# Another order for the prologue of a graph network kernel: table loads, statistics, root products, block weights

**Profile.** How to read it: one execution, slowest core, us unless ns; L and a number is a source line. 1 busy time by engine, 2 the same in 40 slices (tenths; PEclk the granted TensorE clock), 3 DMA queues, 4 the chain that set the end, 5 groups by cost and what they waited for, 6 DMA issues and landing times.

```text
span 2785.6 us, 49903 instructions
## 1 busy us (share of the span) xinstructions
PE 2248.1 (81%) x13973; PEld 1836.2 (66%) x13973; DVE 1662.6 (60%) x5874; ACT 924.6 (33%) x2613; POOL 2028.8 (73%) x2148
## 2 busy tenths in 40 slices
PE   2888778888767677888888866798888888999997
PEld 1667666777755566666777756576666666677676
DVE  6445555555433445444566655477777777777776
ACT  4222222222211222222333322244444444444443
POOL 2677777777777677777777777577777777777775
PEclk9999999999977899999999988699999999999998
DMA  8211111222232111111222222221111212112113
GB/s 222 65 53 53 53 54 55 60 60 60 59 109 59 49 53 53 53 54 53 58 59 61 59 61 58 50 57 57 56 57 57 57 56 57 57 57 57 56 57 86
DMA packets 111154, 174.49 MB, mean 63 GB/s; under 512 B 38666, under 2 KB 72280, under 8 KB 110922
## 3 DMA queue, kind: packets, MB, share of 16 engines
q0 software_dynamic: 69008, 143.28, 18.3%
q1 hardware_dynamic: 41994, 29.34, 3.7%
HBM read 159.43 MB, written 17.13 MB: 63 GB/s over the span
## 4 chain that ended last, share of the span: by engine, by line
POOL 40%; issue 30%; PE 13%; DMA 9%; DVE 5%; ACT 3%; DVEq 1%; POOLq 1%; ACTq 0%
POOL GT L649 39%; DMA GT<-table_h,STAGE 6%; PE PS L1509 5%; DMA GT<-table_y,STAGE 2%; PE PS L1393 2%; PE PS L1421 2%; PE PS L1475 1%; PE PS L1480 1%; PE PS L1375 1%; DVE OH L961 1%; ACT SS L1208 1%; DVE ACC L899 1%; ACT ARENA L1227 1%; DVE ARENA L1048 0%; DVE HOT_KEY L982 0%
## 5 line engine op out<-in xcount | busy, mean ns | idle before, releaser
L649 POOL DMA_INDIRECT GT<-table_h,STAGE x1344 | 1280.1, 952 | 449.0 <-issue 402.2
L649 POOL DMA_INDIRECT GT<-table_y,STAGE x784 | 739.7, 943 | 261.5 <-issue 228.6
L1393 PE MATMUL PS<-OH,GT 128*128 128x128 f32 x2688 | 566.8, 313 | 302.7 <-DMA GT<-table_h,STAGE 276.4
L1393 PEld LDWEIGHTS PS<-OH,GT 128*128 128x128 f32 x2688 | 420.7, 202 | 428.0 <-DMA GT<-table_h,STAGE 342.0
L899 DVE TENSOR_TENSOR ACC<-ACC,PS 128x32 f32 x1360 | 256.1, 188 | 587.7 <-PE PS L1375 423.6
L1208 ACT ACTIVATE SS<-PS 128x512 f32<-128x512 f32 x336 | 200.7, 597 | 1187.4 <-PE PS L1393 1187.4
L1509 PE MATMUL PS<-OH,ARENA 128*128 128x128 f32 x3136 | 443.8, 301 | 104.0 <-DVE ARENA L1051 104.0
L1509 PEld LDWEIGHTS PS<-OH,ARENA 128*128 128x128 f32 x3136 | 409.7, 211 | 131.6 <-DVE ARENA L1051 130.9
L1271 ACT ACTIVATE GS<-GT,V 128x128 f32<-128x128 f32 x784 | 299.0, 397 | 316.3 <-DMA GT<-table_y,STAGE 315.4
L1375 PE MATMUL PS<-SS,WREL 128*128 128x128 f32 x2704 | 391.5, 292 | 12.6 <-DVE ACC L899 8.4
L961 DVE TENSOR_SCALAR OH<-IOTA,V 128x128 f32<-128x128 f32 x1344 | 377.6, 360 | 26.0 <-PE PS L1393 21.5
(11 more groups left out here) (141 smaller groups left out, 1898.4 us busy)
## 6 DMA issues: line engine op xcount, KB each, us to landing
GT<-table_h,STAGE POOLq DMA_INDIRECT x1344, 2.5
GT<-table_y,STAGE POOLq DMA_INDIRECT x784, 2.5
basis_t<-in_basis SPq DMA_DIRECT2D x1, 4000.0 KB
ARENA<-basis_t SPq DMA_DIRECT2D x200, 20.0 KB
table_h<-ACC SPq DMA_DIRECT2D x23, 128.0 KB
table_y<-TB SPq DMA_DIRECT2D x23, 128.0 KB, 1.8
out_x<-X SPq DMA_DIRECT2D x1, 2944.0 KB
X<-in_x SPq DMA_DIRECT2D x3, 768.0 KB, 12.1
```

The costliest lines, as they stand in the source:

```text
L649: pool.indirect_dma_start(out=GT[:, s * ST_TILES + j, :], out_offset=None, in_=table, in_offset=IDX(ap=STAGE[:, s, j:j + 1], axis=0)).then ...
L1393: last = nc.tensor.matmul(PS[:, B_OUT + s % 2, j * P:(j + 1) * P], rows, OH[:, s % 2, j, :], start=True, stop=True)
```

**Old kernel.**

- time, median of 3 runs: 2793.94 us (2791.95 to 2794.23)
- the profiled execution, its time: 2787.45 us
- the profiled execution, its span: 2785.6 us
- busy: TensorE, GpSimd, VectorE, ScalarE: 2248.1, 2028.8, 1662.6, 924.6 us
- chain that ended last: GpSimd 40%, issue 30%, TensorE 13%, DMA 9%, VectorE 5%

**Task.**

```
h = relu(layernorm(x))
ew = (edge_weight - min) / (max - min + 1e-8)
for W, root, b in layers 1, 2:                 # relu between the two
    m = sum_r (edge_type == r) * (h[src] @ W[r]) * ew
    h = segment_sum(m, dst) + h @ root + b
x = x + h
h = relu(layernorm(x))
w = relu(edge_attr_10 @ fc1 / sqrt(10)) @ fc2 / sqrt(100)
y = blockwise(h, W_l1);  g = y[src]            # 32 scalars and 32 vectors
m = products of w, g and edge_attr_4           # four kinds, 256 columns
x = x + blockwise(h, W_si) + 0.5 * blockwise(segment_sum(m, dst) / 4, W_l2)
```

**Patch.** The tables of destinations, sources and types are loaded by hardware queues (SyncE and ScalarE) as integers into scratch columns and converted by GpSimd, where the software queue converted them on the way. The edge weights go over SyncE's queue behind the rows, the edge attributes behind the block weights. Statistics of groups one and two stand between the span operations, those of groups three and four ahead of the wait for the edge weights. The first root matrix is loaded first, its products use four banks in place of two and four column copies stand between the norms; VectorE copies them out ahead of the keys. The scaling of the block weights stands between layers one and two. Scratch of the general path moves to the other half of ACC.

```diff
@@ gpsimd
-            pool.dma_start(DSTS, d["dst_st"]).then_inc(s_dst, 16)
-            pool.dma_start(V[:, SRC, 0:IN_TILES], d["src"]).then_inc(s_src, 16)
             nc.gpsimd.memset(V[:, :, IN_TILES:ALL_TILES], 0.0).then_inc(s_epad, 1)
...
-            pool.wait_ge(s_x[1], 16)
-            pool.dma_start(V[:, EW, 0:IN_TILES], d["ew"]).then_inc(s_ew, 16)
-            pool.dma_start(V[:, DST, 0:IN_TILES], d["dst"]).then_inc(s_edge, 16)
-            pool.dma_start(V[:, TYP, 0:IN_TILES], d["typ"]).then_inc(s_edge, 16)
-            pool.dma_start(V[:, SH:SH + 4, 0:IN_TILES], d["sh"].rearrange("k p t -> p k t")).then_inc(s_edge, 16)
+            pool.wait_ge(s_dst, 16)
+            nc.gpsimd.tensor_copy(DSTS, DSTSI).then_inc(s_dst, 1)
+            pool.wait_ge(s_src, 16)
+            nc.gpsimd.tensor_copy(V[:, SRC, 0:IN_TILES], SRCI).then_inc(s_src, 1)
+            pool.wait_ge(s_edge, 2 * 16)
+            nc.gpsimd.tensor_copy(V[:, DST, 0:IN_TILES], DSTI).then_inc(s_edge, 1)
+            nc.gpsimd.tensor_copy(V[:, TYP, 0:IN_TILES], TYPI).then_inc(s_edge, 1)
@@ sync
+            sp.dma_start(V[:, EW, 0:IN_TILES], d["ew"]).then_inc(s_ew, 16)
+            sp.dma_start(DSTI, d["dst"]).then_inc(s_edge, 16)
+            sp.dma_start(TYPI, d["typ"]).then_inc(s_edge, 16)
             sp.wait_ge(s_wst, 1)
...
+            sp.dma_start(V[:, SH:SH + 4, 0:IN_TILES], d["sh"].rearrange("k p t -> p k t")).then_inc(s_sh, 16)
             sp.dma_start(basis_t[:, 0:IN_TILES * P], d["basis"]).then_inc(s_basis, 16)
@@ vector
             rows_stats(0)
-            v.wait_ge(s_dst, 16)
-            nc.vector.tensor_reduce(TST[:, 0, :], DSTST, AX.X, ALU.min)
+            v.wait_ge(s_dst, 16 + 1)
+            link(nc.vector.tensor_reduce(TST[:, 0, :], DSTST, AX.X, ALU.min))
+            rows_stats(1)
             link(nc.vector.scalar_tensor_tensor(DSTM, DSTS, float(NO_NODE), DSTS, ALU.is_lt, ALU.mult))
+            rows_stats(2)
             link(nc.vector.reduce_max(TST[:, 1, :], DSTMT, AX.X))
...
-            rows_stats(1)
-            rows_stats(2)
             rows_stats(3)
+            rows_stats(4)
             v.wait_ge(s_ew, 16)
...
-            rows_stats(4)
             v.wait_ge(s_const, 5)
...
-            v.wait_ge(s_src, 16)
-            v.wait_ge(s_edge, 3 * 16)
+            v.wait_ge(s_src, 16 + 1)
+            v.wait_ge(s_edge, 2 * 16 + 2)
+            v.wait_ge(s_root, 2 * 16)
+            root_copies()
...
-            v.wait_ge(s_w, 8 * 16)
-            root_copies()
-
+            v.wait_ge(s_w, 6 * 16)
+            nc.vector.tensor_copy(W0I[:, 2:2 + ALL_STS], W0B[0:1, :])
+            rgcn(0, table_1_stages, 3)
             v.wait_ge(s_bd, 16 * 16)
             nc.vector.tensor_scalar(BD[:, 0:2, :], BD[:, 0:2, :], float(MUL) ** -0.5, None, ALU.mult)
...
-            nc.vector.tensor_copy(W0I[:, 2:2 + ALL_STS], W0B[0:1, :])
-            rgcn(0, table_1_stages, 3)
             v.wait_ge(s_x2, 16)
@@ scalar
+            act.dma_start(DSTSI, d["dst_st"]).then_inc(s_dst, 16)
+            act.dma_start(ROOT[:, 0, :], d["root1"]).then_inc(s_root, 16)
+            act.dma_start(BIAS[:, 0:1], d["b1"].rearrange("(f o) -> f o", o=1)).then_inc(s_root, 16)
+            act.dma_start(SRCI, d["src"]).then_inc(s_src, 16)
...
                 norms(g, half, GROUP_AT[g + 1])
+                if g + 1 < GROUPS:
+                    columns(g)
             nb = bodies(act)
...
-            for i in range(PREP_STEPS):
+            for i in range(GROUPS - 1, PREP_STEPS):
                 columns(i)
@@ tensor
-                    nc.tensor.transpose(PS[:, B_COLS + i % 2, cols(c)], X[:, i * PREP + c, :], IDENT[:, :])
+                    nc.tensor.transpose(PS[:, i % 4, cols(c)], X[:, i * PREP + c, :], IDENT[:, :])
...
-                nc.tensor.matmul(PS[:, B_BASE + i % 2, :], ROOT[:, 0, :], SS[:, i % 2, :],
+                nc.tensor.matmul(PS[:, B_BASE + i % 4, :], ROOT[:, 0, :], SS[:, i % 2, :],
...
             pe.wait_ge(s_const, 5)
-            pe.wait_ge(s_w, 8 * 16)
+            pe.wait_ge(s_root, 2 * 16)
+            transposed_rows(0)
+            for i in range(PREP_STEPS):
+                if i + 1 < PREP_STEPS:
+                    transposed_rows(i + 1)
+                root_product(i)
+            pe.wait_ge(s_w, 6 * 16)
             nb = bodies(pe)
...
-            transposed_rows(0)
-            for i in range(PREP_STEPS):
-                if i + 1 < PREP_STEPS:
-                    transposed_rows(i + 1)
-                root_product(i)
```

More of the change, by code:

```diff
@@ L191, in build @@
         GENI = ARENA[:, 0:FAST_TILES + IOTAS].bitcast(i32)
+        at = FAST_TILES + IOTAS
+        SRCI, DSTI, TYPI = (ARENA[:, at + k * IN_TILES:at + (k + 1) * IN_TILES].bitcast(i32) for k in range(3))
+        DSTSI = ARENA[0:ST_P, at + 3 * IN_TILES:at + 3 * IN_TILES + 2 * ST_EDGES].bitcast(i32).rearrange(
+            "p (k e) -> p k e", k=2)
         LEASTI = GENI[0:1, 0:FAST_TILES]
@@ L233, in build @@
         SOME = 4
-        land = ACC[:, 0, 0:ALL_TILES * SOME].rearrange("p (t f) -> p t f", f=SOME)
+        land = ACC[:, 1, 0:ALL_TILES * SOME].rearrange("p (t f) -> p t f", f=SOME)
         at = 0
@@ L239, in carve @@
             at += n
-            return ACC[:, 0, at - n:at]
+            return ACC[:, 1, at - n:at]
         FILL_TILES = ALL_TILES // 16
@@ L264, in build @@
         s_w = sem("weights_loaded")
+        s_root = sem("first_root_loaded")
+        s_sh = sem("edge_attributes_loaded")
         s_bdz = sem("blocks_zeroed")
@@ L482, in _ @@
                              d[f"W{l + 1}"].rearrange("r i o -> i r o")).then_inc(s_w, 16)
-                sp.dma_start(ROOT[:, l, :], d[f"root{l + 1}"]).then_inc(s_w, 16)
-                sp.dma_start(BIAS[:, l:l + 1], d[f"b{l + 1}"].rearrange("(f o) -> f o", o=1)).then_inc(s_w, 16)
+            sp.dma_start(ROOT[:, 1, :], d["root2"]).then_inc(s_w, 16)
+            sp.dma_start(BIAS[:, 1:2], d["b2"].rearrange("(f o) -> f o", o=1)).then_inc(s_w, 16)
             sp.dma_start(FC1[:, :], d["fc1"]).then_inc(s_w, 16)
@@ L702, in root_copies @@
                     v.wait_ge(r_mm[0], i + 1)
-                    nc.vector.tensor_scalar(ACC[:, 0, step_cols(i)], PS[:, B_BASE + i % 2, :],
+                    nc.vector.tensor_scalar(ACC[:, 0, step_cols(i)], PS[:, B_BASE + i % 4, :],
                                             BIAS[:, 0:1], None, ALU.add).then_inc(r_ev[0], 1)
@@ L774, in glink @@
                     link(ins, g_v)
+                v.wait_ge(s_sh, 16)
                 glink(nc.vector.memset(FILL, 0.0))
@@ L1118, in columns @@
                     act.wait_ge(r_mm[0], i - 1)
-                nc.scalar.activation(SS[:, i % 2, :], PS[:, B_COLS + i % 2, :], ACT.Copy).then_inc(ht_ready[0], 1)
+                nc.scalar.activation(SS[:, i % 2, :], PS[:, i % 4, :], ACT.Copy).then_inc(ht_ready[0], 1)
             def table_copy(n, b):
@@ L1234, in rgcn @@
                 rgcn_loop(act, nb, body, stages, ticks, lambda count, fast: None, head, first)
-            act.wait_ge(s_src, 16)
+            act.wait_ge(s_src, 16 + 1)
+            with act.If(nb < GEN_BODIES):
+                first_stages(0, HEAD_TILES)
+                settle(act)
+            for i in range(GROUPS - 1, PREP_STEPS):
+                columns(i)
             with act.If(nb > FAST_BODIES):
@@ L1240, in _ @@
                 settle(act)
-            with act.If(nb < GEN_BODIES):
-                first_stages(0, HEAD_TILES)
-                settle(act)
-            for i in range(PREP_STEPS):
-                columns(i)
             act.wait_ge(ss_zero[0], 1)
@@ L1275, in conv_body @@
                 return supertile
+            act.wait_ge(s_sh, 16)
             relu(0, 0)
@@ L1304, in transposed_rows @@
                 pe.wait_ge(s_norm[0], (i + 1) * PREP)
-                if i > 1:
-                    pe.wait_ge(ht_ready[0], i - 1)
+                if i > 3:
+                    pe.wait_ge(ht_ready[0], i - 3)
                 for c in range(PREP):
-                    last = nc.tensor.transpose(PS[:, B_COLS + i % 2, cols(c)], X[:, i * PREP + c, :], IDENT[:, :])
+                    last = nc.tensor.transpose(PS[:, i % 4, cols(c)], X[:, i * PREP + c, :], IDENT[:, :])
                 last.then_inc(tp_mm[0], 1)
@@ L1313, in root_product @@
                 pe.wait_ge(ht_ready[0], i + 1)
-                if i > 1:
-                    pe.wait_ge(r_ev[0], i - 1)
-                nc.tensor.matmul(PS[:, B_BASE + i % 2, :], ROOT[:, 0, :], SS[:, i % 2, :],
+                if i > 3:
+                    pe.wait_ge(r_ev[0], i - 3)
+                nc.tensor.matmul(PS[:, B_BASE + i % 4, :], ROOT[:, 0, :], SS[:, i % 2, :],
                                  start=True, stop=True).then_inc(r_mm[0], 1)
```

**Effect.** Change in run time: +0.26%.

The changed kernel takes 2798.95 us (median of 11 runs, 2796.43 to 2800.65) where the kernel before takes 2791.95 us (11 runs beside it, 2787.61 to 2794.23): ratio 1.0026, 95% interval 1.0017 to 1.0035. It is slower, by 7.0 us.

The account below looks back on a forecast made before the run. GpSimd's gathers, 1.29 us each, were taken to pace the loops. A 2.5 us gain to the opening, a count 4 us later or earlier, and 0 to 2 us for moved weights led to 2790 us, range 2779 to 2801.

Parts of the forecast that it names:

- from the late conversion to the body count: Prologue: if the idle time before the first iota stays, conversion ends near 16 us, count 4 us later, loop 2 us late.
- The hopeful branch: Prologue: if the idle time goes with the software-queue transfers, the count comes 4 us earlier and some 6 us are gained.
- The wait for the edge weights: Prologue, before the body count: a wait counted as 11.39 us of the chain, claimed to be removed by the change.
- that the idle time may go: GpSimd, ahead of the first iota: the 9.84 us gap might vanish together with the software-queue transfers.
- From the count to the loop: Prologue, body count to loop opening: about 26 us where before it took 29, so 2.5 us gained.
- The terms named for this stretch: Count to loop: block-weight work (2.5 us) and four root steps (about 5) removed; keys and 3.9 us register loads now follow.
- the gathers pace the loops: Layer loops: GpSimd's 1,344 gathers in two layers set the pace at 1.29 us each.
- a microsecond at the opening is about one at the end: Prologue: a microsecond saved before the supertile loop opens, near 68.6 us, is about one saved at the end.
- The strongest way to the slower side: Prologue: the gap stays and edge attributes, right ahead of the 4 MB basis copy, slow the first gathers; about 2800 us.
- The block weights between the layers: Between layers one and two: the weights moved there were to cost 0 to 2 us.

**Why the prediction was wrong.**

The prediction held no change to be likeliest: forecast 2790 us, range 2779 to 2801, chances 0.42 for a time within 0.2% of the kernel before and 0.21 for a slower one. The time fell into the range, but on the other side: 2798.95 us beside 2791.95, 7.0 us slower.

*The main cause.* GpSimd converts the destination table behind its iotas, and the first iota does not start before 13.44 us. So the first span operation on VectorE (the search for the smallest and largest destinations) starts at 17.14 us in place of 8.24, the body count that every engine waits for comes late, and the loop that lets the gathers on opens late. Shown from both sides. With nothing but the conversion moved ahead of the iotas, the changed kernel's loop opened 6.5 us sooner and it took 2790.8 us beside 2789.17 for the kernel before (ratio 1.0005, interval 0.9995 to 1.0014). With nothing but this table loaded as integers over ScalarE's queue and converted behind the iotas, the kernel before opened its loop 6.4 us later and went from 2787.11 to 2793.15 us (1.0020, interval 1.0010 to 1.0030).

*The step that failed: from the late conversion to the body count.* The prediction said that, if the idle time ahead of the first iota stays, the conversion ends near 16 us, where the table had been ready at 8.24, the count comes 4 us later and the loop opens 2 us late. The mechanism was named and mis-sized. The first span operation started 8.9 us later, about as read; but the count came 11.0 us later (50.54 us against 39.58), and the loop opened 10.3 us late. Two terms were missing. The statistics of two groups that now stand between the span operations (18.40 to 23.02 and 24.27 to 28.11 us, 8.5 us) had been named without a price; with them the last span value was ready 17.5 us later. The trip of the span values through DRAM was left out. In the changed kernel it takes 16.6 us from the first store's issue to the use (31.46 to 48.07), and VectorE waits for its end; before, 23.1 us lay between the two (13.99 to 37.11), filled with other work and a wait of 2.98 us for the edge weights. So 17.5 us of delay, less the 6.5 us by which the trip is now shorter than that stretch, gives the 11.0.

*The hopeful branch fails at the same step.* If the idle time did not hold the conversion, the count was to come 4 us earlier and some 6 us to be gained. With the conversion ahead of the iotas the first span operation started at 8.83 us, as if there were no idle time, and the count still came 4.4 us later than before (43.94 us): the statistics stood between the span operations, and VectorE waited 2.94 us for the end of the trip. Nothing was gained (ratio 1.0005). The wait for the edge weights, counted as 11.39 us of the chain, had held VectorE itself for only 2.98 us. With the statistics of the two groups put back behind the span operations, and the conversion left behind the iotas, the count moved by only 1.5 us, since VectorE then had its late work still to do. Both moves together are in no run.

*Also off: that the idle time may go.* It was put down as possibly part of the software-queue transfers. They are gone from ahead of the first iota, and it is 10.76 us in place of 9.84; with the conversion ahead of it it is 8.17 us and the first iota still starts at 14.27 us. In all seven traces the first iota starts between 13.4 and 14.7 us, whatever stood before it.

*From the count to the loop: 2.5 us were forecast as gained, 0.7 came* (28.1 us in place of 28.8). The terms named for this stretch do not add up to the forecast: 2.5 and 5 us were taken off, and the 6.1 us of keys and 3.9 us of register loads, had they followed in full, would have added 10. Before, only two of the thirteen root products ran beside the keys, and none beside the loads. Four root steps did go beside the norms. But the other nine start 5.3 us after the count, when ScalarE has read it, their first product takes 2.07 us where the later ones take 1.02, they go on at 1.30 us a step until 68.5 us, and the register loads (2.31 us) and the keys follow in series.

*Right: the gathers pace the loops, and within one order of the prologue a microsecond at the opening is about one at the end.* Gathers kept 1.29 us each. The late conversion in the kernel before cost 6.4 us at the opening and 6.0 us of time; moved ahead of the iotas in the changed kernel it gave back 6.5 us at the opening and, by the ratios, 0.21% or about 6 us. That the opening counts and not the first gather is shown too: with the table stores on another queue the first gather came 3.0 us earlier, the loop opened 2.1 us later, and the time was no lower (ratio 1.0036). Between the old order and the new the rule does not hold: the opening came 10.3 us later and the time 7.0.

*Not foreseen: four microseconds come back in the first round of the loop.* From its opening to gather 17 it takes 13.5 us in the kernel before and 13.0 with the late conversion alone, but 9.5 to 9.9 us in the changed kernel and in the four other kernels with its order of root products. In the old order, with all root products behind the wait for the body count, TensorE pauses inside the first relation products, 3.11 us with nothing in the profile to release it, and the ring of gather buffers stands 7.37 us at gather 17; in the new order there is no such pause and the ring stands 3.45 us. With the old order and the late conversion the pause is there again (2.56 us). TensorE's timeline of the kernel before:

```profile
76.30 0.79 PE L1375 MATMUL PS<-SS,WREL 128*128 128x128 f32 x2 [3.11 <-issue]
```

So the kernel with the early conversion opens its loop 3.7 us later than before and still has gather 672 at the same time. What the pause is, is open. One thing in the traces goes with it: in both kernels that pause, a packet of 16 KB on a DMA queue that the profile calls "instruction" starts in the first microsecond of the pause (between 73.5 and 74 us in the kernel before); in the five others one moves 6 us or more ahead of the loop's first product, while TensorE stands idle (between 72.5 and 73 us in the changed kernel). Whether TensorE waits for that packet, no run shows; a later one, near 82.5 us with the early conversion, goes with no pause.

*The strongest way to the slower side* was that the idle time stays and the edge attributes, right ahead of the basis copy, slow the first gathers: about 2800 us. That the measured time lies near this is luck: the idle time stayed, but with the attributes loaded early the ratio was 1.0025, as without. *The block weights between the layers* had been given 0 to 2 us. Between gathers 672 and 673 lie 13.3 us in the kernel before and 13.9 in the changed one, 13.5 to 14.7 in the other kernels that have the weights there, but also 13.9 in the old order with the late conversion, where the weights had not moved: no cost is shown.

*Between layers two and three* the changed kernel loses another 1.5 us in the profiled pair (24.40 us of waiting against 22.87). The instructions are the same but for one record, and TensorE's granted clock is lower there, 0.54 against 0.66, nearer the lower of its two levels of 1.2 and 2.4 GHz. The two stretches, kernel before and changed kernel (start and end, length; busy of TensorE, its loads, VectorE, ScalarE, GpSimd, with the number of instructions; then the granted clock, DMA share and GB/s):

```profile
1762.00:1786.00 24.00, 13.86 (x61) 11.16 (x62) 9.08 (x38) 5.91 (x18) 1.06 (x2) 0.66 0.19 34
```

```profile
1770.40:1795.80 25.40, 15.79 (x62) 12.40 (x62) 9.20 (x38) 5.91 (x18) 0.96 (x2) 0.54 0.17 32
```

With the old order and the late conversion alone the wait there was 23.89 us, and with the conversion ahead of the iotas, where no time was lost, 24.47. Whether any of it belongs to the change stays open; the medians do not need it.

**What to carry to other kernels.**

A conversion that rode on a transfer for nothing becomes an instruction in some engine's queue: ask what stands ahead of it there, above all an idle time that the profile puts down to "issue", and who waits for the result. When a producer moves later, follow its value to the use, trips through DRAM included: a trip that was hidden by other work is slack, and once the slack is used up every further microsecond counts in full. And before crediting an earlier start, look which of two starts is the later one: here the first gather started 3.0 and 6.9 us sooner in two kernels and the time did not follow it, because the ring of gather buffers then waited for the loop.

**What the runs showed of the hardware that was not expected.**

The first iota of GpSimd comes after 8.2 to 12.0 us in which the engine waits for nothing that the profile shows, while memsets and a conversion ahead of it run at once. The Trainium skill ("GPSIMD Engine Reference", section "Instruction dispatch") says that the first call to a freshly loaded kernel pays a load of about 6 us that no profile instruction shows. The trace agrees in kind, an idle time that no instruction fills, and is longer here; that it is such a load, no run shows.

Three stores of 4.3 KB in all, from 98 partitions to DRAM, took 8.9 us from the end of the last issue until SyncE went on, with the DMA engines nearly idle (share 0.03). SyncE's waits in the changed kernel (us in total, times, longest):

```profile
SPq L486 <- DMA wide_d<-FLAG: 8.9, 1, 8.9
```

The Trainium skill ("DMA: Bandwidth & Descriptors", section on the anatomy of one DMA on the software path) gives a fixed cost of about 2 us for a transfer. These three stood on a hardware queue, so the figure is for another path, and they took over four times that; the measurement decides here.

While GpSimd converted two tables, small operations of VectorE on 128x10 elements took 0.84 and 0.70 us, where the same ones take 0.17 us in the kernel before. GpSimd's timeline of the changed kernel, then VectorE's:

```profile
20.72 0.86 POOL L614 CAST V<-ARENA 128x800 f32<-128x800 int32 x1 [2.81 <-DMA ARENA<-in_typ]
21.52 0.87 POOL L615 CAST V<-ARENA 128x800 f32<-128x800 int32 x1
```

```profile
20.76 0.84 DVE L694 TENSOR_SCALAR MOM<-MOM 128x10 f32<-128x10 f32 x1
...
21.70 0.70 DVE L698 TENSOR_TENSOR DEV<-MOM 128x10 f32<-128x10 f32 x1
```

Each of the two ends with the conversion beside it, at 21.60 and 22.40 us where the conversions end at 21.58 and 22.39. That looks like standing until the conversion is done, and not like a slower pace. Six operations in four other runs show the same: 0.62 to 0.82 us in place of 0.15 to 0.17, each with its end within 0.04 us of a conversion's.
